# Values and Gram matrix of a unit made one unit later in the last layer of a four-layer cross-attention kernel

### What does this kernel compute?

```python
q   = heads(hidden_states @ W_q)
k_t = heads(text_ehs @ W_k)                      # text_ehs: 371 tokens
v_t = heads(text_ehs @ W_v)
probs_t  = softmax(einsum('bhsd,bhtd->bhst', q, k_t) * attn_scale)
text_out = einsum('bhst,bhtd->bhsd', probs_t, v_t)
qsem = _l2norm(einsum('bhst,bte->bhse', probs_t, text_ehs))
sem  = einsum('bhse,bne->bhsn', qsem, _l2norm(ip_ehs))   # e: the 512 context channels
probs_ip = softmax(q @ k_ip * attn_scale + 0.5 * sem) * spatial_mask
out = (text_out + probs_ip @ v_ip) @ W_out + b_out + residual
```

### Which lines change?

In the last layer (units 24 to 31) only the key pieces of unit s + 1 keep their places in slot s. The value and Gram pieces of unit s get places in slot s itself, spread over the first nine tenths of it. Slot 23 thereby has only the keys of unit 24, and slot 31, in which no projections stood, has the values and Gram matrix of unit 31. No instruction's work changes, and the chain of the projections keeps its order.

```diff
+def parts(u):
+    return [(p, part) for p in range(len(pieces(u))) for part in range(parts_of(u, p))]
+
+
 def fractions(s):
     steps = []
     if s + 1 < UNITS:
-        fill = [(p, part) for p in range(len(pieces(s + 1))) for part in range(parts_of(s + 1, p))]
+        fill = [n for n in parts(s + 1) if layer(s + 1) < 3 or pieces(s + 1)[n[0]][0] == "K"]
         steps += [(0.9 * k / len(fill), "kv", s + 1, n) for k, n in enumerate(fill)]
         if s % 2:
             steps += [(0.40 if s < 0 else 0.36, "Q", (s + 1) // 2, 0), (0.42 if s < 0 else 0.41, "Q", (s + 1) // 2, 1)]
+    if s < UNITS and layer(s) == 3:
+
+        fill = [n for n in parts(s) if pieces(s)[n[0]][0] != "K"]
+        steps += [(0.9 * k / len(fill), "kv", s, n) for k, n in enumerate(fill)]
```

### What does the profiler show before the change?

The page is one execution under the profiler, slowest core; times in us unless marked ns, Lnnn a source line. Parts: engine busy times, 40 slices in busy tenths (PEclk is TensorE's granted clock), DMA queues, the critical chain, the costliest instruction groups (busy, mean ns, idle before and its releaser), DMA issues.

```text
span 1236.5 us, 29326 instructions
## 1 busy us (share of the span) xinstructions
PE 1204.4 (97%) x11672; PEld 848.2 (69%) x11672; DVE 710.3 (57%) x1840; ACT 460.3 (37%) x907; POOL 220.9 (18%) x410
## 2 busy tenths in 40 slices
PE   8899999999999999999999999999999999998998
PEld 6567767677777777777777777766666666665655
DVE  3556665666566566565555555546555555556553
ACT  2353444534444444444444443313231313132232
POOL 2121111111111111110100010012222223232231
PEclk9999999999999999999999999999999999999999
DMA  7977334353544533354344443223021302020000
GB/s 239 208 201 147 98 81 122 77 118 98 130 111 103 144 96 95 94 132 102 81 114 109 94 103 83 58 54 80 11 73 30 86 30 64 25 52 2 14 2 10
DMA packets 170631, 110.32 MB, mean 89 GB/s; under 512 B 107528, under 2 KB 170428, under 8 KB 170496
## 3 DMA queue, kind: packets, MB, share of 16 engines
q1 hardware_dynamic: 139680, 75.76, 26.6%
q10 hardware_dynamic: 30528, 32.38, 9.0%
q0 software_dynamic: 288, 0.31, 0.1%
HBM read 46.34 MB, written 1.35 MB: 39 GB/s over the span
## 4 chain that ended last, share of the span: by engine, by line
PE 86%; SPq 6%; DMA 2%; issue 1%; DVE 1%; ACT 1%; POOL 1%; ACTq 1%; POOLq 0%; DVEq 0%
PE kv L1370 15%; PE kv L1217 11%; PE kv L1193 11%; PE scores L1272 8%; PE o_acc L1355 8%; PE scores_t L1320 8%; PE misc L1232 5%; PE kv L1223 3%; PE kv L1184 3%; PE kv L1211 3%; PE misc L1238 2%; PE o_acc L1352 2%; PE scores_t L1412 2%; DMA image_rows<-in_image_rows 1%; PE misc L1297 1%
## 5 line engine op out<-in xcount | busy, mean ns | idle before, releaser
L1626 ACT ACTIVATE probs<-scores_t 128x448 f32<-128x448 f32 (+1 forms) x336 | 232.6, 703 | 351.4 <-PE scores_t L1320 344.9
L1888 DVE TENSOR_REDUCE neg_max<-scores 112x2 f32<-112x154 f32 (+2 forms) x480 | 304.7, 662 | 40.0 <-PE scores L1272 39.2
L1370 PE MATMUL kv<-probs,gram 128*128 128x448 f32 (+1 forms) x480 | 202.3, 552 | 0.0
L1320 PEld LDWEIGHTS scores_t<-q_packed,k_packed 100*128 100x128 bf16 (+3 forms) x1920 | 128.5, 110 | 64.6 <-issue 30.8
L1272 PE MATMUL scores<-k_packed,q_packed 96*112 96x375 bf16 x640 | 160.3, 332 | 7.2 <-DVE neg_max L1888 5.1
L1320 PE MATMUL scores_t<-q_packed,k_packed 100*128 100x112 bf16 (+3 forms) x1920 | 148.4, 215 | 8.5 <-ACT probs L1626 5.5
L2195 POOL TENSOR_TENSOR gp<-gp 128x448 f32<-128x448 f32 x79 | 89.3, 1130 | 255.9 <-DVE gp L1949 255.9
L1949 DVE TENSOR_TENSOR gp<-kv,probs 128x448 f32<-128x448 f32 (+1 forms) x120 | 74.9, 624 | 101.8 <-PE kv L1370 101.6
L1370 PEld LDWEIGHTS kv<-probs,gram 128*128 128x128 f32 (+1 forms) x480 | 83.3, 185 | 67.6 <-issue 62.2
L1355 PE MATMUL o_acc<-probs,v 128*22 128x112 f32 (+3 forms) x3840 | 121.9, 261 | 1.3 <-ACT probs L1626 1.0
L1217 PE MATMUL kv<-wb_v,ctx 128*128 128x320 f32 (+2 forms) x384 | 120.0, 438 | 0.5 <-ACT v L1519 0.5
(11 more groups left out here) (200 smaller groups left out, 1477.0 us busy)
## 6 DMA issues: line engine op xcount, KB each, us to landing
k_packed<-k_parts SPq DMA_DIRECT2D x150, 187.5 KB, 3.7
ctx<-in_ctx ACTq DMA_DIRECT2D x32, 750.0 KB, 5.3
q_packed<-q_parts SPq DMA_DIRECT2D x180, 56.0 KB, 2.0
k_packed<-k_parts SPq DMA_DIRECT2D x42, 149.0 KB, 3.3
k_packed<-k_parts SPq DMA_DIRECT2D x192, 23.5 KB, 2.4
k_packed<-k_parts SPq DMA_DIRECT2D x192, 23.4 KB, 2.3
q_packed<-q_parts SPq DMA_DIRECT2D x186, 14.0 KB, 1.8
small_v_rep<-small_v ACTq DMA_DIRECT2D x16, 128.0 KB
```

What stands on the lines that cost most here:

```text
L1320: last = mm(ST[which][0:r, j * SQ:(j + 1) * SQ], KP[u % 3][0:XROWS, h, 128 * c:128 * c + r], QP[u % 3][0:XROWS, h, :], start=True, stop=True)
L1370: m = mm(dst[0:r, 0:4 * SQ], GM[u % 3][j][0:rj, 128 * (i - j):128 * (i - j) + r], PT[gn % 3][0:rj, j, :], start=(j == 0), stop=(j == i))
L1626: nc.scalar.activation(PT_ALL[0:r, places[0]:places[-1] + 1:max(1, places[-1] - places[0]), c, :], ST_ALL[0:r, used[0]:used[-1] + 1, 0:4 * ...
L1888: last = v.tensor_reduce(MX[:, s * H + h:s * H + h + 2], SB_[0:SQ, :, t0:t1], AX.X, ALU.max, negate=True)
```

### How long did it take before?

| | |
|---|---|
| median of three runs | 1239.37 us (1239.1 to 1241.33) |
| the profiled execution's own time | 1238.38 us |
| its span in the trace | 1236.5 us |
| TensorE matmuls (PE) busy | 1204.4 us, 97% |
| VectorE (DVE) busy | 710.3 us, 57% |
| ScalarE (ACT) busy | 460.3 us, 37% |
| GpSimd (POOL) busy | 220.9 us, 18% |
| share of TensorE in the chain that ended last | 86% |

### What did the forecast say?

TensorE was taken to bound the kernel where the change acts; closing one late gap saves 3.1 us idle + 4.3 us lower clock = 7.4 us, so 1239.4 - 7.4 = 1232.0, put at 1233.0 us, between 1229.0 and 1241.0.

### Faster or slower?

Faster: a run takes 0.53% less time than it did.

The changed kernel takes 1233.86 us (median of 13 runs, 1230.54 to 1237.96) against 1239.59 us (13 runs, 1237.85 to 1243.45). The ratio is 0.9947, 95% interval 0.9935 to 0.996: 0.5% faster. In a later comparison, on the chip of the last pair of experiments, the ratio was 0.9963 (0.9949 to 0.9977).

The account below looks back on a forecast made before the run.

Parts of the forecast that it names:

- closing one gap of TensorE late in the last layer: From 1134 to 1146 us, unit 31's values and Gram matrix fill TensorE's idle time and keep the clock up: 7.4 us.
- kept 1 us back: Some of the gap may stay, as ScalarE and busy VectorE release the projection banks: 1233 us instead of 1232.0.
- the sum: At the gap from 1134 to 1146 us: 3.1 us idle plus 4.3 us lower clock, 7.4 us, all on the path.
- the larger term: Behind the first idle time, busy stretches at clocks 0.55, 0.50 and 0.67 lose about 4.3 us, regained if the gap closes.
- the term that was mis-sized: TensorE's idle time from 1134 to 1146 us, 1.30 + 1.05 + 0.74 = 3.1 us, regained if the gap closes.
- neutral in the middle of the layer: Moving 13.4 us of TensorE work per unit about one unit later costs and gains nothing in the middle.
- Beside its own scores: For the last unit, 13.4 us of independent work laid beside its scores, where the gap is, exceeds the 3.1 us idle.
- long before: In the kernel before, unit 31's projections were made long ahead of the gap, so nothing else is ready there.
- The danger that was named: Next unit's keys packed late, scores waiting 1.9 us in eight units: 15.2 us against 7.4, so 1247 us; slower 0.13.

Follow-up runs that it names:

- the last pair of experiments: The changed kernel and the kernel with only units 30 and 31 moved, each against the kernel before on a second chip: 1235.58 us (0.9963) and 1233.92 us (0.9951).

### Why was the prediction right, and where it was not?

**The time and its cause.** The forecast was 1233 us, by closing one gap of TensorE late in the last layer; 1233.86 us was measured, against 1239.59 us. The main cause of the gain is that the values and Gram matrix of the last unit now stand in this gap. In the kernel before, TensorE was idle there for 3.1 us, and its granted clock then fell from 1.00 to 0.50, the lower of its two levels (1.2 instead of 2.4 GHz), for about 10 us (0.55, 0.50 and 0.67 in three windows of 4 us). After the change the same stretch has no idle time up to 1146 us and a clock of 1.00. When the projections of the first seven units of the layer were moved in the same way and only the last unit's were left where they had been, the gap stayed open and the kernel took 1243.34 us, ratio 1.0026 (1.0014 to 1.0037). When only the last two units were moved, the ratio was 0.9951 (0.9934 to 0.9967) beside 0.9963 (0.9949 to 0.9977) for the whole change on the same chip, and on another chip it was 0.9972 (0.9956 to 0.9988). So the gain comes from the end of the layer, and the first six units add none that these runs show. That the number came so close is in part luck: the forecast kept 1 us back in case a part of the gap stayed open, but the gap closed, and what was missing from the sum was lost elsewhere.

**The clock was the larger term, as forecast.** The sum was 3.1 us of idle time and 4.3 us for the lower clock, 7.4 us; about 5.7 us came, and 4.9 us when the two kernels were compared again on a second chip (1235.58 against 1240.45 us). There the mean granted clock of all runs rose from 0.9914 to 0.9946, so (1 - clock) x span, which is the most that the lower clock can have taken, fell from 10.7 to 6.7 us. That is 4.0 us, while the mean span became 4.6 us shorter. About 0.8 us of the 4.0 may be idle time at the lower clock (1.05 us at 0.55 and 0.74 us at 0.50 in the profile before). That the clock costs time by itself is shown by the kernel before with 14 matmuls that nothing reads put into the gap, none of its own work moved. It keeps a clock of 1.00 there and comes out at 0.9985 (0.9972 to 0.9997), with (1 - clock) x span 3.6 us smaller, and in the profiled executions the same steps, from the last unit's scores at the head of the gap to a product 15 us behind them, take 12.70 us instead of 15.45 us. So 2.75 us on the path are the clock's alone in these two executions. This is less than the 4.3 us of the sum; TensorE still waits for VectorE there, and how much of the rest goes into these waits was not isolated. The Trainium skill ("TensorE: Matmul & The Clock Gate", What's actually happening) says that the throttled state is the default and that activity releases it; the runs agree, since the clock stayed at 1.00 where 14 matmuls without use stood in the gap.

**The idle time was in part given back: the term that was mis-sized.** The prediction called the move neutral in the middle of the layer. It was not. The gap of 3.1 us closed, but TensorE, which had been busy all through the middle of the layer, is now idle there for 1.2 us: 0.67 us between 880 and 920 us, where a Gram product waits 0.4 us for VectorE's copy of the Gram matrix, 0.34 us between 1000 and 1040 us, where a transpose waits 0.2 us for VectorE's sum, and 0.15 us between 1080 and 1100 us. From 820 us to the end its idle time fell from 10.45 to 8.63 us, by 1.8 us instead of 3.1. As much new idle time (1.3 us) stands there when only the last two units are moved, and none when only the last one is, so it does not grow with the number of units moved. The kernel with seven units moved and the gap open shows the price of the shift: 1.2 us of new idle time in the middle and a gap of 3.6 us instead of 3.1, together 1.7 us, where its span without the clock's part is 1.8 us longer. Put together, 1.8 us of idle time and 4.0 us for the clock, less the 0.8 us that stand in both, make 5.0 us, beside the 4.6 us by which the mean span fell. The span without the clock's part varies too much between sets of runs to measure the idle time by itself: it fell by 0.5 us with the whole change, and with the last two units alone moved by 2.0 us on the same chip and by 0.1 us on another.

**"Beside its own scores" was not the condition.** The prediction had it that laying 13.4 us of work beside the last unit's scores is enough. It is not: with the last unit alone moved the time was 1239.01 us, ratio 1.0001 (0.9987 to 1.0015). Nor had its projections been made "long before", as the prediction read the kernel before: the last of them ended at 1126.9 us there, 8.8 us ahead of the gap. With the last unit alone moved the projections of the unit ahead still came early, so the last unit's could be taken early too, and the last of them was done at 1137 us, ahead of most of the gap; 2.5 us of idle time and the fall of the clock stayed. In the whole change the unit ahead is late as well, and since all projections stand in one chain in the order of the units, its lateness holds the last unit's work back until the gap. That moving the unit ahead makes the difference is shown: with it moved too the ratio was 0.9951 and 0.9972 on two chips, and the idle time of the gap went from 2.5 to 0.1 us. The prediction reached the right number because it judged the whole change, but its reason named the place of one unit's work and not what keeps that work from being done sooner.

**The danger that was named did not come.** The strongest way to a slower kernel was that the keys, now behind the values and the Gram matrix in the chain, would be packed late and the scores wait 1.9 us in each of eight units (1247 us). After the change the list of TensorE's waits from 700 us on has no wait left of the matmuls that make the scores for the maxima, neither for packed keys nor for the maxima ahead; what the shift costs is the new idle time of 1.2 us above.

### What carries over to other kernels?

A pipeline whose filler is the next unit's work has none left for its last unit, and a profile that shows TensorE at 97% can still hold one gap there, whose dearest part, as here, is the fall of the clock behind it. Work held back for the end helps only if something keeps it from being taken earlier: look at the order that comes out and at what stands on either side of the gap, not at the place that was given. A kernel with the gap filled by matmuls that nothing reads shows whether the fall of the clock costs time: compare how long the same steps take, 12.70 against 15.45 us here. Idle time that is closed in one place must be looked for in the others: here 1.2 of 3.1 us came back.

### What had not been expected of the hardware

In the kernel before the clock fell at about 1138.4 us although no single idle time in that stretch ahead of it was longer than 1.3 us (1.30 us, then scores and other products, then 0.58 us, during which it fell). Behind a later gap of similar make (idle times of 0.44, 0.25 and 0.51 us) the same changed kernel showed a fall to 0.62 in one profiled execution and none in another. Runs of one kernel on one chip differ by several microseconds (1236.9 to 1242.6 us before, 1231.8 to 1239.6 us after the change, on one chip), and the mean granted clock of a run ranged there from 0.988 to 0.996 before and from 0.992 to 0.997 after. One profiled execution of each therefore says little about a gain of this size.
